# Merged weight products in a memory attention, and bias rows, shared masks and paired keys in a DPP attention

## The edit

In the memory attention the weights are multiplied together once, at the start of the stage: Wq with Wk, and Wv with Wo. The scores are then (x Wq Wk^T) against x itself, and the values come out already projected; the key projection, its copy to SBUF, the output projection and the copy ahead of it no longer exist. The key bias and the query bias enter as a 97th row against a row of ones, and the value bias goes through Wo. The probabilities now stand on the left of the value product, so its result has tokens in the rows.

In the DPP attention the biases of the token-wise projections become a 97th row of the weights against a row of ones, in place of products with one row. One mask product covers the scores of two heads and starts their accumulation. The keys of two heads share 32 rows (16 each), against queries that are zero in the other 16, so that the front has seven units in place of eight.

```diff
 # memory attention: once
+                for ho in range(2):
+                    at = slice(ho * HC, (ho + 1) * HC)
+                    for h in range(2):
+                        nc.tensor.matmul(s_ps[ho][0:HC, 0:C + 1], wqT[:, h, at], wkT[:, h, :], start=h == 0,
+                                         stop=h == 1)
+                    for h in range(2):
+                        nc.tensor.matmul(q_ps[0:HC, ho, 0:C], wvT[:, h, at], wo[:, h, :], start=h == 0, stop=h == 1)
...
+                pe.wait_ge(folds_ready, 2)
...
 # memory attention: every image, TensorE
-                    pe.wait_ge(kT_ready, counted(n))
-                    project(k_ps, wk).then_inc(k_ready, 1)
+                    pe.wait_ge(qT_ready, counted(n))
+                    for ho in range(2):
+                        for h in range(2):
+                            ins = nc.tensor.matmul(q_ps[0:HC + ho, ho, :], wqk[:, h, ho * HC:(ho + 1) * HC + ho],
+                                                   keys[0:HC, u, h, 0:T], start=h == 0, stop=h == 1)
+                    ins.then_inc(q_ready, 1)
...
-                    project(q_ps, wq).then_inc(q_ready, 1)
...
-                            ins = nc.tensor.matmul(s_ps[t][:, 0:T + M], qT[:, u, h, t * P:(t + 1) * P], kT[u][:, h, :],
+                            ins = nc.tensor.matmul(s_ps[t][:, 0:T + M], qT[0:HC + h, u, h, t * P:(t + 1) * P],
+                                                   keys[0:HC + h, u, h, :],
                                                    start=h == 0, stop=h == 1)
                         ins.then_inc(scores_ready, 1)
-                    before("values")
+                    before()
                     nxt("turn")
-                    before("project")
                     nxt("project")
...
-                    for h in range(2):
+                    pe.wait_ge(y_used, counted(n))
+                    for t in range(2):
+                        at = slice(t * P, (t + 1) * P)
                         for j in range(2):
-                            nc.tensor.matmul(o_ps[:, h, :], v[:, u, j, h * HC:(h + 1) * HC], pT[:, j, :],
+                            nc.tensor.matmul(y_ps[:, t * C:(t + 1) * C], pT[:, j, at], v[:, u, j, :],
                                              start=j == 0, stop=False)
-                        ins = nc.tensor.matmul(o_ps[:, h, :], vm[:, h * HC:(h + 1) * HC], pmT[:, :],
+                        ins = nc.tensor.matmul(y_ps[:, t * C:(t + 1) * C], pmT[:, at], vm[:, :],
                                                start=False, stop=True)
-                    ins.then_inc(o_ready, 1)
+                    ins.then_inc(y_ready, 1)
...
 # DPP attention
-        UNITS = {1: (0, 1, 2), 2: (3, 4, 5), 3: (6, 7)}
+        UNITS = {1: (0, 1, 2), 2: (3, 4), 3: (5, 6)}
...
                             for h in range(2):
-                                nc.tensor.matmul(part, tT[:, h, t * P:(t + 1) * P], wtok[:, h, c0:c1], start=h == 0,
-                                                 stop=False)
-                            ins = nc.tensor.matmul(part, ones_row[:, :], btok[:, c0:c1], start=False, stop=True)
+                                ins = nc.tensor.matmul(part, tT[0:HC + h, h, t * P:(t + 1) * P],
+                                                       wtok[0:HC + h, h, c0:c1], start=h == 0, stop=h == 1)
...
+                            pair = s_ps[j // 2][:, 0:2 * nk].rearrange("p (k x) -> p k x", k=2)
+                            nc.tensor.matmul(pair[:, :, nk - P:nk], ident_bf[:, :],
+                                             mask_bf[:, :].unsqueeze(1).broadcast_to([P, 2, P]), start=True,
+                                             stop=False, skip_group_check=True)
...
-                        nc.tensor.matmul(o, qkT[rows, u, j, t * P:(t + 1) * P], qkT[rows, u, 4 + j, 0:nk],
-                                         start=True, stop=False, skip_group_check=True)
-                        ins = nc.tensor.matmul(o[:, nk - P:nk], ident_bf[:, :], mask_bf[:, :], start=False,
-                                               stop=True, skip_group_check=True)
+                        ins = nc.tensor.matmul(o, qkT[rows, u, j, t * P:(t + 1) * P], qkT[rows, u, 4 + j // 2, 0:nk],
+                                               start=False, stop=j % 2 == 1, skip_group_check=True)
...
                     for h in range(2):
-                        nc.tensor.matmul(m_ps[:, 0:C], yT[:, h, :], wp[:, h, :], start=h == 0, stop=False)
-                    nc.tensor.matmul(m_ps[:, 0:C], ones_row[:, :], bp[:, :], start=False,
-                                     stop=True).then_inc(S["proj_ready"], 1)
+                        ins = nc.tensor.matmul(m_ps[:, 0:C], yT[0:HC + h, h, :], wp[0:HC + h, h, :], start=h == 0,
+                                               stop=h == 1)
+                    ins.then_inc(S["proj_ready"], 1)
```

More of the change, by code:

```diff
@@ L1022, in memory_attention_phase @@
         m = Mem(nc, ctx, "l3a")
-        wq = m.sb("wq", [HC, 2, C])
-        wk = m.sb("wk", [HC, 2, C])
-        wv = m.sb("wv", [HC, 2, C])
+        wqT = m.sb("wqT", [HC, 2, C])
+        wkT = m.sb("wkT", [HC, 2, C + 1])
+        wvT = m.sb("wvT", [HC, 2, C])
         wo = m.sb("wo", [HC, 2, C])
-        memT = m.sb("memT", [HC, 2, M])
         bq = m.sb("bq", [HC, 2])
-        bk = m.sb("bk", [HC, 2])
-        bv = m.sb("bv", [P, C])
+        bv = m.sb("bv", [HC, 2, P])
+        wqk = m.sb("wqk", [HC, 2, C + 1])
+        bqk = m.sb("bqk", [HC + 1, 2])
+        wvo = m.sb("wvo", [HC, 2, C])
+        bvo = m.sb("bvo", [P, C])
         bo = m.sb("bo", [P, C])
@@ L1036, in memory_attention_phase @@
         xn = m.sb("xn", [P, 2, 2, C])
-        tT = m.sb("tT", [HC, 2, 2, T])
-        qT = m.sb("qT", [HC, 2, 2, T])
-        kT = [m.sb(f"kT{k}", [HC, 2, T + M]) for k in range(2)]
+        keys = m.sb("keys", [HC + 1, 2, 2, T + M])
+        qT = m.sb("qT", [HC + 1, 2, 2, T])
         v = m.sb("v", [P, 2, 2, C])
@@ L1101, in _ @@
             def _(act):
-                for s in (xn_ready, tT_ready, qT_ready, kT_ready, probs_ready, oT_ready):
+                for s in (xn_ready, tT_ready, qT_ready, probs_ready):
                     act.sem_inc(s, 1)
                 rstd_steps_act(nc, act, moments_ready, half_log, moments, y0, consts["eps"])
-                act.wait_ge(weights_in, 9 * 16)
-                act.wait_ge(mem_ps, 1)
-                for k in range(2):
-                    for h in range(2):
-                        nc.scalar.activation(kT[k][:, h, T:T + M], k_ps[:, h, 0:M], ACT.Identity,
-                                             bias=bk[:, h:h + 1]).then_inc(mem_ready, 1)
+                act.wait_ge(folded, 1)
+                for h in range(2):
+                    nc.scalar.copy(wqk[:, h, :], s_ps[h][0:HC, 0:C + 1])
+                nc.scalar.copy(wvo[:, :, :], q_ps[0:HC, :, 0:C])
+                nc.scalar.copy(bqk[0:HC, 0:1], tp[0:HC, 0:1])
+                nc.scalar.copy(bqk[:, 1:2], tp[0:HC + 1, 1:2]).then_inc(folds_ready, 1)
+                act.wait_ge(folds_ready, 2)
                 act.wait_ge(rstd_ready, 1)
@@ L1123, in first @@
                     act.wait_ge(tp_ready, counted(n + 1))
[L1124 to L1128, removed]
+                    nc.scalar.copy(keys[0:HC, u, :, 0:T], tp_ps).then_inc(tT_ready, 1)
                     act.wait_ge(q_ready, counted(n + 1))
                     for h in range(2):
-                        ins = nc.scalar.activation(qT[:, u, h, :], q_ps[:, h, :], ACT.Identity, bias=bq[:, h:h + 1])
+                        ins = nc.scalar.activation(qT[0:HC + h, u, h, :], q_ps[0:HC + h, h, :], ACT.Identity,
+                                                   bias=bqk[0:HC + h, h:h + 1])
                     ins.then_inc(qT_ready, 1)
@@ L1142, in rest @@
                     nxt()
-                def late(n, u):
-                    act.wait_ge(o_ready, counted(n + 1))
-                    nc.scalar.copy(oT[:, :, :], o_ps[:, :, :]).then_inc(oT_ready, 1)
                 normal(0, 0)
-                pipelined_late(act, first, rest, late)
+                pipelined_late(act, first, rest, lambda n, u: None)
             @block.vector
             def _(dve):
+                nc.vector.memset(keys[HC:HC + 1, :, 1, :], 1.0).then_inc(ones_ready, 1)
                 moment_steps(nc, dve, stats, stats_ready, moments_ready, x_res, moments)
+                dve.wait_ge(folded, 1)
+                nc.vector.tensor_copy(bvo[:, :], v_ps[:, 0:C]).then_inc(folds_ready, 1)
                 chain0 = Chain(dve, dve_chain0)
@@ L1199, in _ @@
             def _(pe):
-                for s in (tp_ready, q_ready, k_ready, v_ready, scores_ready, pT_psum, o_ready, y_ready):
+                for s in (tp_ready, q_ready, v_ready, scores_ready, pT_psum, y_ready):
                     pe.sem_inc(s, 1)
@@ L1203, in _ @@
                 for ho in range(2):
+                    at = slice(ho * HC, (ho + 1) * HC)
                     for h in range(2):
```

(103 more changed lines are left out.)

63 lines of the change are left out of this document (31 added, 32 removed).

## The computation

```python
# memory attention, per image: 256 tokens x, 8 memory rows, D = 192
q = x @ Wq + bq
kv = concat([x, memory])            # 264 rows
k, v = kv @ Wk + bk, kv @ Wv + bv
y = softmax(q @ k.T / sqrt(D)) @ v @ Wo + bo

# DPP attention, per image: 12 heads of 16 channels
q, k, v = split(x @ W_attn.T + b_attn, 3)
def token(i, q_i, k, v):            # every head, every token
    sim = where(arange(T) <= i, k @ q_i, -inf)
    _, top_idx = top_k(sim, 8)
    # for every single and pair of the 8 slots, joined with token i:
    #   score = log det of the Gram matrix of their keys, over the set's size
    #   out   = softmax(their dots with q_i) @ their values
    # result: softmax(scores) @ outs
y = heads_joined @ W_proj.T + b_proj
```

## The kernel as it stood

| | |
|---|---|
| time, median of 3 (lowest, highest) | 7,303.45 us (7,303.02, 7,303.49) |
| the profiled execution's own time, and its span | 7,300.08 us, 7,298.4 us |
| busy in the span: PE, DVE, ACT, POOL | 75%, 66%, 29%, 20% |
| mean granted clock of TensorE | 0.737 |

### One profiled run, no edit

The page is one execution under the profiler, slowest core; times in us unless marked ns, Lnnn a source line. Parts: engine busy times, 40 slices in busy tenths (PEclk is TensorE's granted clock), DMA queues, the critical chain, the costliest instruction groups (busy, mean ns, idle before and its releaser), DMA issues. The chain is left out here.

```text
span 7298.4 us, 140457 instructions
## 1 busy us (share of the span) xinstructions
PE 5446.1 (75%) x47540; PEld 4038.3 (55%) x47541; DVE 4837.5 (66%) x10669; ACT 2134.9 (29%) x5792; POOL 1469.3 (20%) x1237
## 2 busy tenths in 40 slices
PE   6777768878888888888888888752693597439990
PEld 2333337656565656666656666642583375439990
DVE  5777762279999999999999999972464333212223
ACT  3443332223333333333333333322120232223330
POOL 2233321100000000000000000004325200264446
PEclk8777779966666666666666666655896799569995
DMA  4000000011111111111111111111222101111113
GB/s 132 7 7 7 5 0 6 7 59 60 60 65 66 60 61 64 66 60 64 61 66 60 66 60 66 60 49 48 72 76 73 29 0 30 55 60 46 46 43 106
DMA packets 139796, 369.76 MB, mean 51 GB/s; under 512 B 29250, under 2 KB 94539, under 8 KB 113588
## 3 DMA queue, kind: packets, MB, share of 16 engines
q1 hardware_dynamic: 105428, 283.72, 11.4%
q0 software_dynamic: 33792, 78.69, 3.4%
HBM read 286.83 MB, written 75.50 MB: 50 GB/s over the span
## 5 line engine op out<-in xcount | busy, mean ns | idle before, releaser
L2653 PE MATMUL l2a_g<-l2a_feat,l2a_onehot 128*128 128x33 bf16 x27648 | 782.5, 184 | 331.3 <-DVE l2a_onehot L2528 202.7
L2653 PEld LDWEIGHTS l2a_g<-l2a_feat,l2a_onehot 128*128 128x128 bf16 x27648 | 762.3, 101 | 410.8 <-issue 349.9
L2600 PE MATMUL l2a_s<-l2a_qkT 32*128 32x128 f32 (+1 forms) x1536 | 632.1, 504 | 0.0
L2520 DVE TENSOR_REDUCE l2a_dots<-l2a_prod 128x144 f32<-128x2304 f32 x192 | 490.1, 2553 | 14.1 <-DVE l2a_det L2404 9.4
L1898 PE MATMUL l_y<-l_hc,l_selT 128*96 128x512 f32 x384 | 298.5, 872 | 262.1 <-POOL l_hc L1736 261.5
L2576 PE MATMUL l2a_a<-l2a_tT,l2a_wqk 96*96 96x256 f32 x1024 | 399.3, 575 | 21.5 <-ACT l2a_tT L2168 21.5
L2528 DVE TENSOR_SCALAR l2a_onehot<-l2a_spread,l2a_pos 128x4096 bf16<-128x4096 bf16 x288 | 360.7, 1280 | 43.2 <-DVE l2a_sc L2423 20.5
L1736 POOL TENSOR_TENSOR l_hc<-l_hs,l_bc 128x512 f32<-128x512 f32 x192 | 243.4, 1268 | 711.9 <-DVE l_hs L1803 710.7
L2289 POOL TENSOR_TENSOR l2a_rest_f<-l2a_feat 128x384 f32<-128x384 f32 x32 | 30.8, 963 | 1704.6 <-ACT l2a_feat L2181 1704.6
L2625 PE MATMUL l2a_m<-main_ident,l2a_pv 128*96 128x128 f32 x2304 | 335.8, 317 | 49.9 <-DVEq L2461 49.9
L2625 PEld LDWEIGHTS l2a_m<-main_ident,l2a_pv 128*96 128x96 f32 x2304 | 329.2, 200 | 56.2 <-issue 52.2
(11 more groups left out here) (411 smaller groups left out, 11626.3 us busy)
## 6 DMA issues: line engine op xcount, KB each, us to landing
l2a_spread<-l2a_idx_rows SPq DMA_DIRECT2D x192, 1024.0 KB, 4.7
rows_in<-main_zeros SPq DMA_DIRECT2D x1, 13824.0 KB, 59.5
l2f_xg<-rows_in SPq DMA_DIRECT2D x72, 192.0 KB, 2.4
rows_out<-l2f_ys POOLq DMA_DIRECT2D x72, 192.0 KB, 2.4
l3f_xg<-rows_in SPq DMA_DIRECT2D x72, 192.0 KB, 2.4
rows_out<-l3f_ys POOLq DMA_DIRECT2D x72, 192.0 KB, 2.4
l3f_w<-in_l3f_w SPq DMA_DIRECT2D x2, 4608.0 KB
l_xT<-in_l_xT SPq DMA_DIRECT2D x16, 384.0 KB, 3.8
```

Source lines behind the costliest of these rows:

```text
L2520: nc.vector.tensor_reduce(dots[:, quad_of(s[2]), 0:NPROD], prod[:, :, :, :], AX.X, ALU.add).then_inc(S["dots_ready"], 1)
L2600: nc.tensor.matmul(o, qkT[rows, u, j, t * P:(t + 1) * P], qkT[rows, u, 4 + j, 0:nk], start=True, stop=False, skip_group_check=True)
L2653: ins = nc.tensor.matmul(o[:, a * FEAT:a * FEAT + 2 * HS + 1], onehot[:, kt, at:at + P], feat3[:, s[1], kt, part, h, 0:2 * HS + 1], start= ...
```

## On the chip

New time over old: 0.9769, so faster.

The changed kernel takes 7,138.3 us (7,129.8 to 7,142.5), beside 7,305.2 us (7,300.3 to 7,316.3) for the kernel before on the same chip: a ratio of 0.9769, 95% interval 0.9758 to 0.9780, or 167 us less. The profiled execution after has a span of 7,139.9 us, 158.5 us less than the one of before.

The account below looks back on a forecast made before the run. The prediction took TensorE to bound the memory attention and VectorE the DPP stage. From 7,303 us it took 118 for the memory attention and 20 for the DPP stage, added 3 for folding: about 7,168 us, range 7,125 to 7,210.

Parts of the forecast that it names:

- The direction: Whole kernel: faster by over 0.2% with chance 0.95, within 0.2% 0.02, slower 0.03.
- the memory attention: Memory attention stage, bound by TensorE: net 3.7 us by 32 images, 118 us less, against 3 us for folding the weights.
- An image of the steady state: Memory attention, each image: 4.4 us of TensorE work goes, some 0.7 us comes back, net 3.7 us less.
- The output and key projections: Memory attention, each image: removing these two products saves 1.41 us and 1.89 us on TensorE.
- The new stall behind the turning of the tokens: Memory attention, each image: TensorE will now wait some 0.7 us there for ScalarE's 0.58 us copy.
- The weighted values: Memory attention, each image: six products of 192 columns take some 2.1 us in place of 3.19, so 1.1 us goes.
- Folding the weights: Memory attention: multiplying the weights together costs some 3 us once, mostly hidden behind the moments.
- The feared way to a slower kernel: Memory attention: gaps halve the clock, some 8.7 us of products per image double, about 7,440 us; slower had chance 0.03.
- the step that failed: DPP stage, bound by VectorE: nearly all removed TensorE work is off VectorE's path, so only some 20 us goes.
- the wait for the output projection: DPP stage: VectorE waits 19.4 us in 25 waits over 26 images; most should end, some 20 us over the stage.

## Review

### Why the prediction was right, and the gain 30 us larger than forecast

**The direction, and the memory attention.** Forecast were 7,168 us in 7,125 to 7,210; measured were 7,138.3 us, 167 us less than before. The time lies in the range though the DPP stage gave 62.4 us in place of the 20 forecast: the range was wide enough for it, and the first two stages, with the same code, were 13.7 us longer in the profiled run after. The main cause is that the merged weights take products off the engine that sets the pace in the memory attention: TensorE was busy 96.52 of 100 us there, the stage went from 467.4 to 354.1 us, and 113.3 us compare with 118 - 3 = 115 forecast. With the memory attention alone changed the kernel got 107 us shorter. With the four query products done twice in the kernel after, an image took 1.73 us more, just what the extra set stands for on TensorE; so TensorE, not a copy or a wait, is what was relieved.

**Its terms.** An image of the steady state was to take 3.7 us less and took 3.65 less, 13.14 us before and 9.49 after; that it came so close is partly luck, as two errors met. The output and key projections, which were removed, were worth about what their rows said: 1.41 and 1.73 us an image (the prediction had 1.89 for the second, its busy time, which overlaps the next products; the starts give 1.73). The new stall behind the turning of the tokens was put at 0.7 us and is 0.67; as a wait of 0.35 us stood at that place before, the way from the turning to the next product grew by 0.58 us only (0.73 to 1.31). The weighted values were mis-sized: scaled by columns they were to fall from 3.19 to 2.1 us and fell to 2.63. Two of their six products have only eight rows, and one of those lasts 0.52 us to the start of the next, as against 0.75 us for two products of 128 rows. That loss was nearly made good by a gain left out of the sum: the query copy is now ready before the scores need it, so the 0.35 us wait of TensorE ahead of them is gone, and the way from the turning of the probabilities to the scores fell from 1.17 to 0.65 us. Folding the weights, put at 3 us without a row, moved the first turning of tokens back by 0.5 us (from 25.4 to 25.9 us behind the stage's start).

The Trainium skill, "TensorE: Matmul & The Clock Gate", section "Why this matters for your kernels", says that a product over 32 rows takes as long as one over 128; the trace agrees that few rows save nothing, with 0.52 us for eight rows beside some 0.37 us for 128, gaps counted.

**The clock fell in the memory attention, but seldom.** The feared way to a slower kernel was half clock between the new gaps, some 270 us more. It came in small. The window from 5,800 to 5,900 us has a granted clock of 0.97 with TensorE 93.29% busy, beside 1.00 before; that is full clock with one stretch of half clock in it. Two images of the kernel after, the same query products in each:

```profile
5870.28 1.97 PE L1233 MATMUL l3a_q<-l3a_keys,l3a_wqk 96*96 96x256 f32 x8 [0.67 <-ACT l3a_keys L1120]
...
5879.77 3.73 PE L1233 MATMUL l3a_q<-l3a_keys,l3a_wqk 96*96 96x256 f32 x8 [0.67 <-ACT l3a_keys L1120]
```

and the six microseconds in the second (length, busy us and instructions of PE, PEld, DVE, ACT and POOL, granted clock, DMA):

```profile
5880.00:5886.00 6.00, 6.00 (x17) 4.83 (x18) 0.21 (x1) 1.71 (x4) 0.00 (x0) 0.50 0.00 0
```

Two of the 32 images took 12.85 and 12.84 us for it in place of 9.49, 6.7 us in all; with the memory attention alone changed it was five images and 11.8 us. Before the change no image behind the first two took more than 13.14 us. The stall ahead of the fall was the same 0.67 us as in images at full clock, so why the clock fell in these few is not shown.

**The DPP stage: the step that failed.** The prediction held that of the work taken from TensorE in this stage "nearly all" was "off VectorE's path", and counted only VectorE's waits for the output projection, some 20 us; the stage became 62.4 us shorter. Its parts, by the traces:

- 52 us come from 30 images of 102.34 us in place of 104.07 (from the reductions of the squares, the second to the last).
- 15 of these are the wait for the output projection, beside the 20 forecast: VectorE idled 31.0 us before 59 additions and 16.0 us before 60 after the change.
- 35 of them are VectorE's own instructions in the weighing. They became 1.17 us shorter for each image (four kinds with two instructions each, 0.20, 0.41, 0.22 and 0.05 us for the two together, and one instruction by 0.29) because GpSimd's squares of the next image's keys had moved off them. Held back to the weighing again, the squares cost 27.7 us of the stage; left out of the kernel before, they freed 31.6 us of it.
- 12 us lie in the first image's front, which nothing hides: 74.2 us from the first turning to the second reduction of squares became 62.5 us.
- The end of the stage grew by 1.2 us.

The prediction asked which engine VectorE waits for, and took VectorE's own durations as fixed. They were not: they held a collision with a third engine, whose start hung on the work being shortened. The chain is: bias products gone, the last front units 4.2 us shorter (9.4 to 5.2), ScalarE's copies and GpSimd's squares earlier, the weighing undisturbed. The bias rows alone brought 56.0 of the 62.4 us. The paired keys alone brought nothing measurable (ratio 1.0003, 0.9994 to 1.0013): their unit stood ahead of a wait for VectorE's indices, which grew from 131.6 to 226.4 us in all, and the granted clock was a little lower (0.65 beside 0.67), so that the squares came no earlier. The shared masks were not tried alone; no more than the rest of some 6 us is left for them and for the parts together.

The Trainium skill, "SBUF — State Buffer", section "Who interferes with whom", says that a VectorE instruction with two inputs in SBUF contends with a GpSimd instruction that reads SBUF, and that a reduction does not. The trace agrees: the products of two tensors went from 695 and 750 ns to 595 and 545, and with GpSimd's squares held back a reduction that they overlapped took 653 ns, as it does away from them. One instruction with a single tensor and a constant was hit as well (463 ns before, 173 after), so two inputs are not the whole list. The prediction didn't look at GpSimd.

A larger collision of the same kind stands in both kernels. VectorE's product `l2a_det`, 128x384 with two inputs, takes 1.97 us beside GpSimd's subtraction of 128x816 and 0.56 us away from it; it is hit once in each image, which makes 42 us over 30 images, more than the 35 that the change set free. In the kernel after:

```profile
3010.43 1.80 POOL L2284 TENSOR_TENSOR l2a_rest_f<-l2a_feat 128x816 f32<-128x816 f32 x1 [33.01 <-DVE l2a_prod L2500]
...
3010.67 1.97 DVE L2391 TENSOR_TENSOR l2a_det<-l2a_both,l2a_feat 128x384 f32<-128x384 f32 x1
```

What moving that subtraction would bring was not tried.

**What stays open.** The first two stages, with the same code, took 1,477.3 us in the profiled run before and 1,491.0 us in the one after, and 1,474.3 to 1,491.6 us over the other six kernels. Some 4 us of the 13.7 go with the bias rows: ahead of the first turning of the DPP stage VectorE waits for a load to land,

```profile
1486.49 0.23 DVE L2318 CAST l2a_ident_bf<-main_ident 128x128 bf16<-128x128 f32 x1 [3.41 <-DMA l2a_pos<-in_l2a_pos]
```

and TensorE is idle ahead of that turning for 34.1 to 34.4 us in all four kernels with bias rows, for 30.1 to 30.2 us in the four without. What moves the rest was not looked for.

### What to carry to other kernels

Where TensorE sets the pace (here it was busy 96.5 of 100 us) and the weights are constant, multiplying them together is worth the removed products' times from start to start; size the new products by their count and columns, and not by their rows. Where another engine is full, look beyond its waits at its slow instructions: compare one form's duration in several places of the trace, and see what runs beside the long ones; here 35 us lay in such collisions, and an earlier start of a third engine freed them; 42 us still lie in another. Ask on which side of a wait for the full engine the work that is taken away stands: here paired keys, ahead of such a wait in step 2, brought nothing, and bias rows, behind it in step 3, brought 56 us of the stage.

### What the hardware showed that was not expected

Removed products did not shorten TensorE's busy time in proportion. From 2,200 to 3,500 us, paired keys alone left it at 1,082.51 us with a granted clock of 0.65, beside 1,084.92 us at 0.67 before; bias rows alone left 1,002.78 us at 0.69; the windows of the two kernels, in this order:

```profile
2200.00:3500.00 1300.00, 1082.51 (x13449) 784.02 (x13449) 1224.41 (x2686) 400.20 (x1428) 72.93 (x61) 0.65 0.17 63
```

```profile
2200.00:3500.00 1300.00, 1002.78 (x13528) 773.73 (x13529) 1233.28 (x2731) 415.79 (x1470) 68.75 (x64) 0.69 0.17 64
```

So in the first of these kernels, without some products over 96 rows, the clock was lower and the rest got slower by about what was saved; in the second, without the products over one row, the clock was higher, though TensorE was busy for less time. Why the clock went opposite ways was not settled. A collision also costs GpSimd: its two smaller squares took 851 ns on average beside the weighing and 567 ns away from it.
